# Neighbour layer of a graph network: source matmuls over fifteen of sixteen batches, the loop over pairs written out, products in order of kind

## The chip, the cores and the metric

The kernel runs on one core of a Trainium2 chip. The core has TensorE (PE, matrix products; PEld is its weight load), VectorE (DVE), ScalarE (ACT), GpSimd (POOL) and SyncE (SP, which issues transfers). They run side by side and meet at semaphores. The metric is the device time of one execution in microseconds (us), lower is better. Times of single instructions are given in us or ns.

## The reference, cut to what matters

Four graph layers run over 3125 nodes with 128 features and 103125 edges, with a layer norm and a residual after each:

```python
x = layernorm(x + gcn_two_layers(x))            # stages enc, gcn1, gcn2 of the kernel
x = layernorm(x + neighbour(x))                 # stages self and neigh
x = layernorm(x + five_edge_layers(x))          # stages edge0 to edge4
x = layernorm(x + product_messages(x))          # stage last, then a gather over the edges
```

The neighbour layer, in which most of the change lies, is:

```python
msg       = feat[edge_src] * edge_weight[:, None]
neigh_sum = segment_sum(msg, edge_dst)
h_neigh   = (neigh_sum / max(deg, 1)[:, None]) @ W_neigh.T
rst       = feat @ W_self.T + b_self + h_neigh
```

Every other layer is a sum over neighbours, then a product with a 128x128 weight matrix plus a bias term. The bias term is scaled per node, so it is an outer product of a row of per-node numbers with the bias (53 rows in the edge layers, where edge features come in too).

## The kernel before, in words

The nodes are 25 tiles of 128. The kernel is written by hand, one program per engine; each engine runs its own list in order and waits on semaphores.

**Spreads and products.** In `gcn1`, `gcn2` and `edge0` to `edge4` the 25 tiles are handled in seven chunks (six of four tiles, one of one tile). For each chunk TensorE does a spread (`spread`, L1616: 75 matmuls of 512 columns against the adjacency matrix `A8`), ScalarE copies the sum out, and TensorE then does that chunk's product (`product(k)`), one chunk behind: for each tile i of the chunk one f32 matmul with the weight matrix (L1554, 128 rows) and right behind it the f32 bias matmul into the same 128 columns (L1559 with one row in gcn1 and gcn2, L1556 with one row in self, L1561 with 53 rows in the edge layers). A stage `last` has a product without a bias. In the profile one f32 matmul of this kind is two records.

**The neighbour layer.** The sums weighted by edge can't use the shared adjacency matrix, so a weighted one is built, two tiles of destinations (a pair, q = 0 to 12) at a time. A pair has sixteen batches of eight columns (the last pair eight batches). For each batch DVE builds one-hot operands (L765, L760, L938; two buffers, so DVE may be at most two batches ahead of TensorE), ScalarE builds the rest of them (`low_hots`, L1296, L1300), and TensorE multiplies them (`group`, L1679: 48 small matmuls for each batch). ScalarE copies each two batches out (`from_group`, L1279). When a pair's sixteen batches are built, its source matmuls can run: 25 source tiles by two destination tiles, 50 f32 matmuls (`neigh`, L1713), into a bank cleared by L1503. They are dealt out behind the batches of the next pair by `sources(g, b)`, numbered s = 2g + b - 1: `turns = 2 * n_g - 3` gives s = 0 to 12, so batch 0 has none, batches 1 to 13 have two source tiles each (the last of them one), and batches 14 and 15 none. At the end of the pair ScalarE copies the sum out (`sums_out`, L1339) and TensorE multiplies it with the weights (`neigh_product`, L1727, two tiles). DVE adds the result of the pair before to X after each pair (`take`, L823, L865, L868).

TensorE's program runs pairs 1 to 10 as a hardware loop of five turns, two pairs in its body, and then pairs 11 and 12 written out; ScalarE's program has the same shape. DVE's program has the pairs written out, with a short inner loop. Pair 0 is built beside the self layer, whose seven chunks each take a transpose (L1572) and a product with bias (L1556).

Of the kernel before, what the change touches and what calls it, by code (L numbers as in the profile page):

```python
# [25 lines left out]
P = 128  # L26
# [14 lines left out]
PAIRS = (NT + 1) // 2  # L41
# [75 lines left out]
def quick_program(nc, a, out, verdict, sems):  # L117
    with ExitStack() as ctx:
# [10 lines left out]
        ident, ones, iota = (const[:, i * P:(i + 1) * P] for i in range(3))  # L129
# [4 lines left out]
        PTc = sb("PTc", [P, 2, CH * P])  # L134
        W = sb("W", [P, 11, P])
        WEDGE = sb("WEDGE", [KA, 5, P])
# [70 lines left out]
        bias = big[0:1, 11800:11800 + 4 * P].rearrange("p (r f) -> p r f", r=4)  # L207

        sq_row = big[0:1, 4500:4500 + NP]
# [4 lines left out]
        AUG = big[0:KA, 0:NP]  # L214
# [134 lines left out]
        slot = [(k - first_item["edge0"] if k >= first_item["edge0"] else place[k]) % 2 for k, it in enumerate(items)]  # L349
# [21 lines left out]
        def z_bank(k):  # L371
            return ps[:, 2 + slot[k], :]
# [802 lines left out]
        def _(act):  # L1175
# [91 lines left out]
            for m in range(10):  # L1267
                half, k = m // 5, m % 5
                if m == 5:
                    root_of()  # L1270
                w = (8 if half == 0 else PAIRS - 8) * P
                act.wait_ge(turn_ready, m + 1)
                to = lists[:, k, half * 8 * P:half * 8 * P + w]
# [16 lines left out]
            def low_hots(k, b, m, ca):  # L1290


                act.wait_ge(hot_used, k + 1)
                act.wait_ge(low_ready, k + 1)
                for c in range(ca):
                    ins = act.activation(squares[:, c * P:(c + 1) * P], iota_b[:, :], ACT.Square,  # L1296
                                         bias=minus_low[:, bass.ds(m * ca + c, 1)])
                ins.then_inc(squared, 1)
                act.wait_ge(squared, k + 1)
                act.activation(hot_low[:, b, (CB - ca) * P:], squares[:, 0:ca * P], ACT.Relu, bias=ones[:, 0:1],  # L1300
                               scale=-1.0).then_inc(low_ready, 1)
# [4 lines left out]
            for m in range(NBAT):  # L1306
                q, c = m // (P // CB), m % (P // CB) * CB
# [27 lines left out]
            def sums_out(q, par, w):  # L1335

                act.wait_ge(p_ready, q + (k0 + 1))
                act.wait_ge(z_ready, q + (k0 - 1))
                act.copy(PTc[:, par, 0:w * P], p_bank(k0 + par)[:, 0:w * P]).then_inc(pt_ready, 1)  # L1339

            def pair_out(q, par, follow, last=False, first=False):

                n_g = CLAST // CG if last else P // CG
                for g in range(n_g):
                    if follow and g == n_g - 1:
                        sums_out(q - 1, 1 - par, 2)
                    if not (last and g == n_g - 1):
                        for b in range(2):
                            m = q * (P // CB) + (2 * g + 2 + b)
                            low_hots(m, b, m, CA_WEIGHT)  # L1350
                    act.wait_ge(hot_used, q * (P // CB) + (2 * g + 2 + 2))
                    from_group(g % 2, AW[:, 2 * par, :, g * CG:(g + 1) * CG], AW[:, 2 * par + 1, :, g * CG:(g + 1) * CG])
                    if first and g < item_count["self"]:
                        move(first_item["self"] + g)
# [3 lines left out]
            low_hots(1, 1, 1, CA_WEIGHT)  # L1358
            pair_out(0, 0, False, first=True)

            with act.Fori(0, (PAIRS - 1) // 2 - 1) as i:
                pair_out(i * 2 + 1, 1, True)
                pair_out(i * 2 + 2, 0, True)
            pair_out(PAIRS - 2, 1, True)
            pair_out(PAIRS - 1, 0, True, last=True)
            sums_out(PAIRS - 1, 0, NT - 2 * (PAIRS - 1))
            root_of()
            def step_parts(k):
# [7 lines left out]
            for j in range(NT):  # L1376
                ins = act.activation(T[:, j, :], X[:, j, :], ACT.Identity, scale=t_scale[:, j:j + 1], bias=t_shift[:, j:j + 1])
# [117 lines left out]
        def _(pe):  # L1495
            mm = pe.matmul
# [11 lines left out]
            for i in range(BLOCKS):  # L1508
                pe.wait_ge(past_ready, i + 1)
                for j in range(NT):  # L1510
                    ins = mm(ps[:, 0, j:j + 1], past[:, i % 3, j * P:(j + 1) * P], ones_b[0:NU, :],
                             start=False, stop=False, skip_group_check=True)
                ins.then_inc(past_used, 1)

            for a_i in (1, 0):
                pe.wait_ge(pos_ready, 2 - a_i)
                by_tile = pos_f[:, a_i, :].rearrange("p (c t) -> p t c", t=U)
                for t in range(U):
                    ins = pe.transpose(ps[:, 4 + 2 * a_i + t // 4, (t % 4) * P:(t % 4) * P + NU], by_tile[:, t, :],
                                       ident[0:NU, 0:NU])  # L1520
# [13 lines left out]
            def product(k):  # L1534

                st, c, w, _ = items[k]
                pe.wait_ge(pt_ready, k + 1)
                if before(k) is not None:
                    pe.wait_ge(*z_taken(before(k)))
                if st == "edge0":  # L1540
                    pe.wait_ge(aug_rows, 64)
                    pe.wait_ge(aug_ready, min(place[k] + 2, 7))
                if st == "enc":
                    mm(z_bank(k)[:, 0:w * P], W[:, 0, :], PTc[:, slot[k], 0:w * P], start=True, stop=True).then_inc(z_ready, 1)
                    return
                for i in range(w):
                    to = z_bank(k)[:, i * P:(i + 1) * P]
                    rows_in = PTc[:, slot[k], i * P:(i + 1) * P]
                    nodes = slice((c + i) * P, (c + i + 1) * P)
                    wi = {"gcn1": 1, "gcn2": 2, "neigh": 3, "self": 10, "last": 9}.get(st)  # L1550
                    if wi is None:
                        wi = 4 + int(st[4:])
                    alone = st in ("neigh", "last")
                    ins = mm(to, rows_in, W[:, wi, :], start=True, stop=alone)  # L1554
                    if st == "self":
                        ins = mm(to, ones[0:1, :], bias[:, 3, :], start=False, stop=True)  # L1556
                    elif st in ("gcn1", "gcn2"):

                        ins = mm(to, sq_row[:, nodes], bias[:, wi, :], start=False, stop=True)  # L1559
                    elif not alone:  # L1560
                        ins = mm(to, AUG[:, nodes], WEDGE[:, wi - 4, :], start=False, stop=True)  # L1561
                ins.then_inc(z_ready, 1)

            def buffers_free(k):
# [91 lines left out]
            for m in range(10):  # L1656
                half, k = m // 5, m % 5
# [4 lines left out]
                for q in range(8 * half, min(8 * half + 8, PAIRS)):  # L1662
                    ins = pe.transpose(psb[:, 4 + m % 4, (q % 8) * P:(q % 8 + 1) * P],
                                       flat[:, k, 2 * q:2 * q + 2, :].rearrange("p j s -> p (j s)"), ident_b[:, :])
# [44 lines left out]
            def neigh(par, w, js):  # L1709

                for j in js:
                    for i in range(w):
                        ins = mm(p_bank(k0 + par)[:, i * P:(i + 1) * P], T[:, j, :], AW[:, 2 * par + i, j, :],  # L1713
                                 start=False, stop=False, skip_group_check=True)
                return ins
# [7 lines left out]
            def neigh_product(q, par, w):  # L1723
                pe.wait_ge(pt_ready, q + (k0 + 1))
                pe.wait_ge(z_free_dve, q + (z_taken(k0 - 1)[1] - 1))
                for i in range(w):
                    ins = mm(z_bank(k0 + par)[:, i * P:(i + 1) * P], PTc[:, par, i * P:(i + 1) * P], W[:, 3, :],  # L1727
                             start=True, stop=True)
                ins.then_inc(z_ready, 1)

            def pair_groups(q, par, follow, n_g=P // CG):

                turns = 2 * n_g - 3

                def sources(g, b):
                    s = 2 * g + b - 1
                    if not follow or not 0 <= s < turns:
                        return
                    if s == 0:
                        neigh_start(q - 1, 1 - par)  # L1740
                    upto = -(-NT * (s + 1) // turns)
                    ins = neigh(1 - par, 2, range(-(-NT * s // turns), upto))
                    if upto == NT:
                        ins.then_inc(p_ready, 1)

                for g in range(n_g):
                    group(g % 2, q * (P // CB) + (2 * g + 1), q * (P // CG) + (g + 1), (1, 2, 3), lambda b: sources(g, b))
                if follow:
                    neigh_product(q - 1, 1 - par, 2)

            pe.wait_ge(x_ready, 2)
            k_self = first_item["self"]
# [5 lines left out]
                    product(k_self + g - 1)  # L1758
            pe.wait_ge(pt_ready, k0)
            pe.wait_ge(*z_taken(k0 - 1))  # L1760
            with pe.Fori(0, (PAIRS - 1) // 2 - 1) as i:
                pair_groups(i * 2 + 1, 1, True)
                pair_groups(i * 2 + 2, 0, True)
            pair_groups(PAIRS - 2, 1, True)
            pair_groups(PAIRS - 1, 0, True, CLAST // CG)
            w_last = NT - 2 * (PAIRS - 1)
            neigh_start(PAIRS - 1, 0, last=True)
            neigh(0, w_last, range(NT)).then_inc(p_ready, 1)
            neigh_product(PAIRS - 1, 0, w_last)


# [711 lines left out]
```

## Time and profile before

| what | value |
|---|---|
| median of 3 runs | 2716.4 us (2709.49 to 2718.62) |
| the profiled execution, its own time | 2721.43 us |
| its span, first to last instruction | 2719.4 us |
| PE busy | 2435.8 us, 90% of the span |
| DVE busy | 1716.2 us, 63% |
| ACT busy | 759.1 us, 28% |
| mean granted TensorE clock | 0.893 of full speed |

Busy shares are means over stages with different limits: the self layer lies at about 638 to 686 us, pairs 1 to 11 of the neighbour layer at 688 to 1070, the edge layers from 1119, the last gather from 1793 to the end. A granted clock of 1.00 is 2.4 GHz and 0.50 is 1.2 GHz.

### The profile page before, as it was taken

To read this page: it belongs to the slowest core of one execution; us is meant where nothing else is said; L and a number is where in the kernel's file an instruction comes from. 1 tells how busy PE (TensorE), PEld (TensorE's weight loads), DVE (VectorE), ACT (ScalarE), POOL (GpSimd) and SP (SyncE) were. 2 spreads that over 40 slices of the span, in tenths; PEclk is the share of its full clock that TensorE was granted. 3 is DMA by queue.
4 is the path that set the end of the run, shared out by engine and by line. 5 is a ranking of instruction groups with operands and counts; after the bars stand their busy time and mean duration, and the time that the engine had idled before them with its cause. 6 is when DMAs were issued, how large, how long until landed. Compare 5 with 4: busy or idle time off the path is not lost.

```text
span 2719.4 us, 73148 instructions
## 1 busy us (share of the span) xinstructions
PE 2435.8 (90%) x30307; PEld 1862.6 (68%) x30307; DVE 1716.2 (63%) x3020; ACT 759.1 (28%) x1777; POOL 705.2 (26%) x736
## 2 busy tenths in 40 slices
PE   4499899887988888799999999969999999999997
PEld 3488554446877777444554545559999899989996
DVE  8999646886888898777010101257766676767764
ACT  2355573004766676433220101020000000000000
POOL 3000000000000000000000000037777777777774
PEclk9555799995877788899999999989999999999998
DMA  5200002571000000111000000012222222222221
GB/s 152 51 0 0 16 1 69 171 138 33 4 4 4 4 4 4 33 38 31 2 1 0 1 1 1 8 47 60 60 60 61 60 63 60 64 65 59 64 61 47
DMA packets 98619, 108.75 MB, mean 40 GB/s; under 512 B 37503, under 2 KB 71460, under 8 KB 98136
## 3 DMA queue, kind: packets, MB, share of 16 engines
q1 hardware_dynamic: 74173, 54.13, 7.7%
q0 software_dynamic: 24224, 51.30, 7.3%
q8 instruction: 184, 3.01, 0.5%
q14 instruction: 38, 0.31, 0.0%
HBM read 99.60 MB, written 8.14 MB: 40 GB/s over the span
## 4 chain that ended last, share of the span: by engine, by line
PE 56%; DVE 15%; POOL 12%; issue 11%; DMA 2%; SPq 1%; DVEq 1%; ACT 1%; POOLq 0%; ACTq 0%
PE quick_ps L1616 23%; POOL quick_big L580 12%; PE quick_ps L1814 7%; PE quick_ps L1713 4%; PE quick_ps L1860 3%; PE quick_ps L1849 3%; PE quick_ps L1691 3%; PE quick_ps L1554 3%; PE quick_ps L1679 2%; DVE quick_hot_high L938 2%; PE quick_ps L1561 2%; DVE quick_hot_high L765 1%; SPq L396 1%; PE quick_ps L1594 1%; DMA quick_big<-quick_low 1%
## 5 line engine op out<-in xcount | busy, mean ns | idle before, releaser
L580 POOL DMA_INDIRECT quick_big<-quick_table,quick_idx x707 | 677.7, 959 | 1942.8 <-DMA quick_table<-quick_T 1724.1
L1616 PE MATMUL quick_ps<-quick_A,quick_T 128*128 128x512 fp8e4 (+1 forms) x2625 | 549.0, 360 | 10.3 <-DVE quick_T L809 10.3
L1814 PE MATMUL quick_ps<-quick_T,quick_A 128*128 128x128 bf16 x7575 | 476.7, 220 | 7.6 <-DVEq L1101 7.6
L1814 PEld LDWEIGHTS quick_ps<-quick_T,quick_A 128*128 128x128 bf16 x7575 | 453.5, 99 | 11.4 <-DVEq L1101 7.8
L1078 DVE TENSOR_TENSOR quick_A<-quick_ps,quick_node_id 128x640 bf16<-128x640 f32 x505 | 378.7, 817 | 32.7 <-PE quick_ps L1808 28.3
L1616 PEld LDWEIGHTS quick_ps<-quick_A,quick_T 128*128 128x128 bf16 x2625 | 218.4, 100 | 243.9 <-issue 26.3
L1849 PE MATMUL quick_ps<-quick_big 128*128 128x128 f32 x1616 | 228.9, 285 | 28.4 <-DVE quick_big L1122 27.4
L1122 DVE TENSOR_TENSOR quick_big<-quick_big,quick_ps 128x512 f32<-128x512 f32 x202 | 138.9, 687 | 172.0 <-PE quick_ps L1849 163.4
L1679 PE MATMUL quick_ps<-quick_hot_high,quick_hot_low 64*128 64x25 bf16 x9600 | 158.6, 174 | 72.8 <-DVE quick_hot_high L938 48.0
L1849 PEld LDWEIGHTS quick_ps<-quick_big 128*128 128x128 f32 x1616 | 197.8, 193 | 37.3 <-DVE quick_big L1122 36.4
L1713 PE MATMUL quick_ps<-quick_big,quick_T 128*128 128x128 f32 x1250 | 211.6, 322 | 0.0
L1679 PEld LDWEIGHTS quick_ps<-quick_hot_high,quick_hot_low 64*128 64x128 bf16 x9600 | 139.1, 96 | 101.6 <-issue 73.1
L1860 PE MATMUL quick_ps<-quick_big 128*128 128x76 f32 x1616 | 204.5, 280 | 0.0
L1471 ACT COPY quick_big<-quick_ps 128x128 f32<-128x128 f32 x101 | 26.9, 266 | 631.4 <-PE quick_ps L1814 580.0
L1616 PE MATMUL quick_ps<-quick_A,quick_big 128*128 128x512 fp8e4 (+1 forms) x1050 | 201.5, 353 | 0.0
L1187 ACT COPY quick_PTc<-quick_ps 128x512 f32<-128x512 f32 (+1 forms) x70 | 37.9, 542 | 575.4 <-PE quick_ps L1616 567.4
L1860 PEld LDWEIGHTS quick_ps<-quick_big 128*128 128x128 f32 x1616 | 189.9, 193 | 6.6
L760 DVE TENSOR_TENSOR quick_hot_low<-quick_iota_b,quick_T 128x768 bf16<-128x768 bf16 x200 | 190.4, 952 | 0.0
L1713 PEld LDWEIGHTS quick_ps<-quick_big,quick_T 128*128 128x128 f32 x1250 | 180.2, 223 | 9.8 <-issue 5.5
L1296 ACT ACTIVATE quick_T<-quick_iota_b,quick_T 128x128 bf16<-128x128 bf16 x400 | 139.1, 397 | 138.1 <-PE quick_ps L1679 135.2
L1616 PEld LDWEIGHTS quick_ps<-quick_A,quick_big 128*128 128x128 bf16 x1050 | 91.2, 98 | 106.0 <-issue 1.6
L938 DVE TENSOR_TENSOR quick_hot_high<-quick_hot_high,quick_T 128x600 bf16<-128x600 bf16 x200 | 155.4, 777 | 0.0
(221 smaller groups left out, 2636.9 us busy)
## 6 DMA issues: line engine op xcount, KB each, us to landing
quick_big<-quick_low SPq DMA_DIRECT2D x101, 256.0 KB, 3.8
quick_big<-quick_table,quick_idx POOLq DMA_INDIRECT x707
quick_big<-in_edge_attr_dram SPq DMA_DIRECT2D x50, 128.0 KB
quick_big<-in_edge_attr_dram SPq DMA_DIRECT2D x100, 64.0 KB
quick_wlist<-quick_big SPq DMA_DIRECT2D x1, 2080.0 KB, 7.5
quick_T<-quick_wlist SPq DMA_DIRECT2D x1, 2080.0 KB, 12.5
quick_table<-quick_T SPq DMA_DIRECT2D x6, 256.0 KB, 2.3
out_dram<-quick_X SPq DMA_DIRECT2D x6, 256.0 KB
```

Of the source, the lines that this page charges most:

```text
L580: pool.indirect_dma_start(out=out_of(r, t), out_offset=None, in_=table[:, :], in_offset=bass.IndirectOffsetOnAxis(ap=idx[:, r, t:t + 1], a ...
L760: return tt(hot_low[:, b, 0:n_c * P].rearrange("p (c l) -> p c l", c=n_c), iota_b[:, :].unsqueeze(1).broadcast_to([P, n_c, P]), wide(lists ...
L938: tt(hot_high[:, b, 1:4, :].rearrange("p k (c j) -> p k c j", c=CB), hot_high[:, b, 0:1, :].rearrange("p k (c j) -> p k c j", c=CB).broadc ...
L1078: ins = tt(hot_src[:, r, j:j + GT, :], ps[:, 5, 0:P].unsqueeze(1).broadcast_to([P, GT, P]), wide(node_id[:, j:j + GT], P), ALU.is_equal)
L1122: tt(sl, sl, ps[:, 7, :].rearrange("p (t f) -> p t f", t=4), ALU.mult).then_inc(msg_ready, 1)
L1296: ins = act.activation(squares[:, c * P:(c + 1) * P], iota_b[:, :], ACT.Square, bias=minus_low[:, bass.ds(m * ca + c, 1)])
L1616: ins = mm(p_bank(k)[:, 0:wide_n], parts[:, j, part, :], A8[:, j, c * P:c * P + wide_n], start=(j == 0 and part == 0), stop=(j == NT - 1 a ...
L1679: ins = mm(ps[:, 4 + 2 * g + h, at:at + NT], hot_low[sl, b, c * P:(c + 1) * P], hot_high[sl, b, part, c * NT:(c + 1) * NT], start=(n_p == ...
L1713: ins = mm(p_bank(k0 + par)[:, i * P:(i + 1) * P], T[:, j, :], AW[:, 2 * par + i, j, :], start=False, stop=False, skip_group_check=True)
L1814: ins = mm(ps[:, 6, 0:P], hot_src[:, r, j, :], T3[:, j, k, :], start=(j == 0 and k == 0), stop=(j == NT - 1 and k == 2))
L1849: ins = mm(ps[:, 7, t * P:(t + 1) * P], ea_t[:, r, :], EWB[:, 4 * h + t, :], start=True, stop=True)
L1860: ins = mm(ps[:, b % 2, bass.ds(col, WIN)], G[:, r, t, :], hot_d[:, r, t, :], start=False, stop=False, skip_group_check=True)
```

## The change

Three edits, on TensorE and ScalarE alone.

1. `turns` becomes `2 * n_g - 1`: s runs from 0 to 14, so the 25 source tiles go behind batches 1 to 15, in the pattern two, two, one. In the last pair they go behind batches 1 to 7 instead of 1 to 5. The sum is then finished behind the pair's last batch, two batches later than before, and ScalarE's `sums_out` and TensorE's `neigh_product` of that pair move into the pair after: the copy behind the first low one-hots of that pair, the product behind its fourth batch.
2. TensorE's loop over pairs 1 to 10 is written out as Python, one copy of the code for each pair. ScalarE's loop stays, shifted by one pair.
3. In `product` the bias matmuls of a chunk's tiles come first, one after the other, and then the weight matmuls, one after the other. The first bias matmul alone starts the bank; the others add.

```diff
-                    if follow and g == n_g - 1:
-                        sums_out(q - 1, 1 - par, 2)
...
+                    if follow and g == 0:
+                        sums_out(q - 2, par, 2)
...
-            with act.Fori(0, (PAIRS - 1) // 2 - 1) as i:
-                pair_out(i * 2 + 1, 1, True)
+            pair_out(1, 1, False)
+            with act.Fori(0, (PAIRS - 3) // 2) as i:
                 pair_out(i * 2 + 2, 0, True)
-            pair_out(PAIRS - 2, 1, True)
+                pair_out(i * 2 + 3, 1, True)
             pair_out(PAIRS - 1, 0, True, last=True)
+            sums_out(PAIRS - 2, 1, 2)
...
                 for i in range(w):
                     to = z_bank(k)[:, i * P:(i + 1) * P]
-                    ins = mm(to, rows_in, W[:, wi, :], start=True, stop=alone)
                     if st == "self":
-                        ins = mm(to, ones[0:1, :], bias[:, 3, :], start=False, stop=True)
+                        mm(to, ones[0:1, :], bias[:, 3, :], start=i == 0, stop=False, skip_group_check=True)
...
                     elif not alone:
-                        ins = mm(to, AUG[:, nodes], WEDGE[:, wi - 4, :], start=False, stop=True)
+                        mm(to, AUG[:, nodes], WEDGE[:, wi - 4, :], start=i == 0, stop=False,
+                           skip_group_check=True)
+                for i in range(w):
+                    ins = mm(z_bank(k)[:, i * P:(i + 1) * P], PTc[:, slot[k], i * P:(i + 1) * P], W[:, wi, :],
+                             start=alone, stop=True, skip_group_check=not alone)
...
-                turns = 2 * n_g - 3
+                turns = 2 * n_g - 1
...
-                if follow:
-                    neigh_product(q - 1, 1 - par, 2)
+                    if follow and g == 1:
+                        neigh_product(q - 2, par, 2)
...
-            with pe.Fori(0, (PAIRS - 1) // 2 - 1) as i:
-                pair_groups(i * 2 + 1, 1, True)
-                pair_groups(i * 2 + 2, 0, True)
-            pair_groups(PAIRS - 2, 1, True)
+            pair_groups(1, 1, False)
+            for q in range(2, PAIRS - 1):
+                pair_groups(q, q % 2, True)
             pair_groups(PAIRS - 1, 0, True, CLAST // CG)
...
+            neigh_product(PAIRS - 2, 1, 2)
```

## Rows read from the trace of the kernel before

**Rows 1.** Busy time by stretch: length, PE, PEld, DVE, ACT, POOL, PEclk, DMA.

```profile
306.00:432.00 126.00, 125.19 (x625) 63.37 (x625) 55.03 (x42) 88.04 (x91) 0.00 (x0) 0.95 0.02 5
688.00:1070.00 382.00, 326.06 (x9609) 290.84 (x9611) 341.46 (x589) 276.83 (x715) 0.00 (x0) 0.80 0.02 4
1304.00:1793.00 489.00, 486.06 (x2577) 251.31 (x2575) 53.60 (x171) 75.93 (x197) 0.00 (x0) 1.00 0.01 4
```

**Rows 2.** Groups of instructions, DVE, 686 to 1070 us.

```profile
L765 DVE TENSOR_TENSOR quick_hot_high<-quick_iota_b,quick_T 128x200 bf16<-128x200 bf16 x178 | 64.5, 362 | 39.9 <-PE quick_ps L1679 39.1
```

**Rows 3.** Timeline, DVE, from the eighth batch of pair three.

```profile
772.99 0.78 DVE L938 TENSOR_TENSOR quick_hot_high<-quick_hot_high,quick_T 128x600 bf16<-128x600 bf16 x1
...
774.83 0.78 DVE L938 TENSOR_TENSOR quick_hot_high<-quick_hot_high,quick_T 128x600 bf16<-128x600 bf16 x1
```

**Rows 4.** Groups, DVE, pairs three, five, seven and nine.

```profile
L765 DVE TENSOR_TENSOR quick_hot_high<-quick_iota_b,quick_T 128x200 bf16<-128x200 bf16 x15 | 5.4, 361 | 6.5 <-PE quick_ps L1679 6.5
...
L765 DVE TENSOR_TENSOR quick_hot_high<-quick_iota_b,quick_T 128x200 bf16<-128x200 bf16 x15 | 5.4, 363 | 6.1 <-PE quick_ps L1679 6.1
...
L765 DVE TENSOR_TENSOR quick_hot_high<-quick_iota_b,quick_T 128x200 bf16<-128x200 bf16 x15 | 5.4, 363 | 6.2 <-PE quick_ps L1679 6.2
...
L765 DVE TENSOR_TENSOR quick_hot_high<-quick_iota_b,quick_T 128x200 bf16<-128x200 bf16 x15 | 5.4, 362 | 4.6 <-PE quick_ps L1679 4.6
```

**Rows 5.** Timeline, PE, start of pair three.

```profile
754.86 0.94 PE L1679 MATMUL quick_ps<-quick_hot_high,quick_hot_low 64*128 64x25 bf16 x56 [4.56 <-DVE quick_hot_high L938]
757.99 0.74 PE L1679 MATMUL quick_ps<-quick_hot_high,quick_hot_low 64*128 64x25 bf16 x40 [2.19 <-issue]
...
759.19 2.08 PE L1713 MATMUL quick_ps<-quick_big,quick_T 128*128 128x128 f32 x8
761.20 0.83 PE L1679 MATMUL quick_ps<-quick_hot_high,quick_hot_low 64*128 64x25 bf16 x48
...
769.03 0.77 PE L1679 MATMUL quick_ps<-quick_hot_high,quick_hot_low 64*128 64x25 bf16 x48
769.74 1.16 PE L1713 MATMUL quick_ps<-quick_big,quick_T 128*128 128x128 f32 x8
```

**Rows 6.** Busy time and granted clock, around pair four.

```profile
790.00:792.00 2.00, 0.89 (x51) 0.79 (x53) 2.00 (x4) 1.22 (x4) 0.00 (x0) 0.50 0.00 0
...
802.00:804.00 2.00, 2.00 (x57) 1.85 (x57) 1.71 (x3) 0.97 (x3) 0.00 (x0) 0.85 0.00 0
```

**Rows 7.** DMA queues, 688 to 1070 us: packets, MB, share.

```profile
q8 instruction: 85, 1.39, 1.6%
```

**Rows 8.** Timeline, PE, start of pair eleven.

```profile
1035.90 0.83 PE L1679 MATMUL quick_ps<-quick_hot_high,quick_hot_low 64*128 64x25 bf16 x48 [1.88 <-DVE quick_hot_high L938]
```

**Rows 9.** Timeline, PE, one product of an edge layer.

```profile
1355.75 0.38 PE L1554 MATMUL quick_ps<-quick_W,quick_PTc 128*128 128x128 f32 x2
1356.06 0.48 PE L1561 MATMUL quick_ps<-quick_WEDGE,quick_big 53*128 53x128 f32 x2
...
1358.98 16.36 PE L1616 MATMUL quick_ps<-quick_A,quick_big 128*128 128x512 fp8e4 x75
```

**Rows 10.** Timeline, PE, one product of the last layer.

```profile
1736.75 1.05 PE L1554 MATMUL quick_ps<-quick_W,quick_PTc 128*128 128x128 f32 x8
1737.64 0.60 PE L1572 MATMUL quick_ps<-quick_const,quick_X 128*128 128x128 f32 x4
```

**Rows 11.** Timeline, PE, four one-row matmuls of 512 columns.

```profile
1099.82 1.03 PE L1503 MATMUL quick_ps<-quick_zero_b 1*128 1x512 bf16 x4
```

**Rows 12.** Timeline, PE, one product of the self layer.

```profile
646.07 0.63 PE L1554 MATMUL quick_ps<-quick_W,quick_PTc 128*128 128x128 f32 x2
...
651.70 1.47 PE L1679 MATMUL quick_ps<-quick_hot_high,quick_hot_low 64*128 64x25 bf16 x96
```

**Rows 13.** Groups of instructions, DVE, stage gcn2.

```profile
L834 DVE TENSOR_SCALAR quick_hot_low<-quick_big,quick_const 128x1024 bf16<-128x1024 bf16 x99 | 41.4, 449 | 28.8 <-PE quick_ps L1582 24.7 <-DMA quick_big<-quick_low 4.0
```

**Rows 14.** Timeline, DVE, a wait in edge0.

```profile
1185.64 0.42 DVE L976 TENSOR_TENSOR quick_big<-quick_big,quick_dis_e 128x256 f32<-128x256 f32 x1 [5.66 <-PE quick_ps L1594]
```

More of the change, by code:

```diff
@@ L1545, in product @@
                     return
+                wi = {"gcn1": 1, "gcn2": 2, "neigh": 3, "self": 10, "last": 9}.get(st)
+                if wi is None:
+                    wi = 4 + int(st[4:])
+                alone = st in ("neigh", "last")
                 for i in range(w):
                     to = z_bank(k)[:, i * P:(i + 1) * P]
-                    rows_in = PTc[:, slot[k], i * P:(i + 1) * P]
                     nodes = slice((c + i) * P, (c + i + 1) * P)
[L1550 to L1553, printed above, removed]
-                    ins = mm(to, rows_in, W[:, wi, :], start=True, stop=alone)
                     if st == "self":
-                        ins = mm(to, ones[0:1, :], bias[:, 3, :], start=False, stop=True)
+                        mm(to, ones[0:1, :], bias[:, 3, :], start=i == 0, stop=False, skip_group_check=True)
                     elif st in ("gcn1", "gcn2"):
-                        ins = mm(to, sq_row[:, nodes], bias[:, wi, :], start=False, stop=True)
+                        mm(to, sq_row[:, nodes], bias[:, wi, :], start=i == 0, stop=False, skip_group_check=True)
                     elif not alone:
-                        ins = mm(to, AUG[:, nodes], WEDGE[:, wi - 4, :], start=False, stop=True)
+                        mm(to, AUG[:, nodes], WEDGE[:, wi - 4, :], start=i == 0, stop=False,
[3 more added lines that the diff above has]
+                             start=alone, stop=True, skip_group_check=not alone)
                 ins.then_inc(z_ready, 1)
@@ L1731, in pair_groups @@
             def pair_groups(q, par, follow, n_g=P // CG):
-                turns = 2 * n_g - 3
+                turns = 2 * n_g - 1
                 def sources(g, b):
                     s = 2 * g + b - 1
-                    if not follow or not 0 <= s < turns:
+                    if s < 0:
                         return
```

## Prediction, made before the changed kernel was timed

> **What bounds the kernel now.** I read the table by stretch first, since TensorE's 90% is a mean over stages with different limits. In gcn1 (from 306 us) and from 1304 to 1793 us TensorE is busy 125.19 of 126.00 and 486.06 of 489.00 us: there each microsecond taken from TensorE is one off the end [rows 1]. In pairs 1 to 11 of the neighbour layer it is busy 326.06 of 382.00 us at a mean clock of 0.80, and DVE 341.46 [rows 1]. The DVE timeline says what a batch costs there: in the undisturbed part one starts every 774.83 - 772.99 = 1.84 us with no gap [rows 3]. So DVE sets the pace, and what lies above it is DVE waiting for TensorE: 39.1 us in all, all in front of L765, the first instruction of a batch [rows 2].
>
> Two things make TensorE late. The groups of DVE by pair show the first: pairs 3, 5, 7 and 9 alone, those behind a turn of the loop, hold 6.5 + 6.1 + 6.2 + 4.6 = 23.4 of the 39.1 us [rows 4]. The timeline of TensorE shows where: at the start of pair 3 it stands 4.56 us before the first batch and 2.19 us more inside the second, the latter with nothing to wait for but its own instructions [rows 5]. Pair 11, written out already, begins after 1.88 us of waiting for DVE and has no such second stop [rows 8]. The second is the clock: after the batches without sources it is at 0.50, 1.2 GHz (790 to 792 us), and it comes back only within 802 to 804, where it is 0.85 [rows 6]. At 1.2 GHz a batch is 0.76 us of groups and 2.00 of sources, 2.76 against DVE's 1.84; at 2.4 GHz it is 0.71 + 1.09 = 1.80 (761.20 is 2.01 after 759.19, and 769.74 is 0.71 after 769.03) [rows 5].
>
> **The change, part by part.**
>
> *The loop written out.* The four turns of the loop go, and pairs 3, 5, 7 and 9 become like the others. These hold 39.1 - 23.4 = 15.7 us of waits in seven pairs, 2.2 each. 23.4 - 4 x 2.2 = 14.6 us; I take 14, since the stop inside the second batch may partly come back elsewhere. Written-out code must be fetched, but the loop's was fetched too: the instruction queue moved 85 packets in this stretch [rows 7], about one for each 226 of the 19,200 records of PE and PEld [rows 1], so its load does not grow. ScalarE's loop stays. Its turn is covered by the 4.56 us today [rows 5], and from then on by TensorE's wait of about 1.9 us before a pair [rows 8] and the two batches that ScalarE is ahead. Without that cover it would cost up to about 2 us a turn, 8 in all.
>
> *Sources over fifteen batches.* The work is the same, 50 f32 matmuls a pair. What changes is the low stretch: one batch without sources in a row instead of three. The clock will, I think, still fall: around the boundary DVE's `take` still separates two batches, and TensorE still has a batch with 0.7 us of work in that gap. At 1.2 GHz each batch with one source tile takes 0.76 + 1.00 = 1.76 us instead of 2.76, so it saves about 1.0 us of lateness; but the product, two matmuls of 0.50, now stands behind the fourth batch, in the slow part, where before it stood in a gap. Nearly even. Bounds: 24.5 us if no wait is left (39.1 - 14.6), and -11 if the product delays each of eleven pairs by 1 us. I take +4, near the middle of what is nearest: the clock rows, which show no reason for it to stay up.
>
> *Products by kind, at 2.4 GHz.* A product of four tiles lasts from 1355.75 to 1358.98, 3.23 us; seven of its eight steps are (1358.98 - 1356.06) / 7 = 0.42 us [rows 9]. Four weight matmuls without bias in between, the product of `last`, take 1737.64 - 1736.75 = 0.89, 0.22 each [rows 10]. So alternating costs 0.20 a step. In the new order two steps change kind and six don't: 2 x 0.42 + 6 x 0.22 = 2.16, a gain of 1.07. The one-tile chunk has the same two changes of kind as before and gains nothing. Six products each of gcn1, edge1, edge2, edge3 and edge4 lie where TensorE is full [rows 1]: 30 x 1.07 = 32.1 us. In gcn2 and edge0 DVE's chain paces too, but it waits for TensorE around products (24.7 us in gcn2 [rows 13]; 5.66 at one product of edge0 [rows 14]), so a shorter product reaches it in part: two of six at the stage's end in full (2.1 us), four at 0.8 (3.2 us), 5.3 each, 10.6 together (0 to 12.8).
>
> *The same in self, at 1.2 GHz.* A product there takes 651.70 - 646.07 = 5.63 us, 0.70 a step [rows 12]; matmuls of one kind at this clock take 2.01 / 4 = 0.50 [rows 5]. 2 x 0.70 + 6 x 0.50 = 4.40, a gain of 1.23, six times 7.4 us.
>
> No row shows a chain of small-row f32 matmuls of 128 columns, so their 0.22 is the open price. From below it is 0.22 like the weight matmuls, from above 0.42 as when alternating. The nearest row, four one-row matmuls of 512 columns, has them overlapped (1.03 us for four, whose columns alone need 4 x 0.21) [rows 11]; I take the low end. The Trainium skill, "TensorE: Matmul & The Clock Gate", section The mechanism, speaks against it: it says that a weight load overlaps a running matmul only where the two use different row groups, and these all use the same one. By it the three following bias steps would stay at 0.42, and the time would be that of the first rival below. The four weight matmuls at 0.22, all on the same rows, don't agree with so strict a reading [rows 10].
>
> *The end of the layer.* The product of pair 11 now stands behind the last sources, and DVE's `take` of it in front of the last one: about 1 us lost.
>
> Sum: 14 + 4 + 32.1 + 10.6 + 7.4 - 1 = 67.1 us. The profiled execution took 2721.43, so it would take 2654; the median of the runs is 5.0 us below it, so 2716.4 - 67 = 2649.
>
> **The rivals.**
>
> *Small-row chains don't overlap* (15%). Each product of four gains 3 x 0.20 = 0.6 less, about 0.5 left where 1.07 was: 0.6 x 30, the same share of 10.6 (6), and 3 x 0.20 x 6 = 3.6 in self go, 28 us together: 2677. For it: nothing in the trace shows such a chain at 128 columns. Against: rows 10 and 11.
>
> *The clock stays up between pairs* (10%). Then nothing is left of DVE's waits, 39.1 instead of 18: 2628. For it: only one batch without sources. Against: it fell in a gap where TensorE stood for only about two microseconds at a time [rows 6, 8].
>
> *The clock stays down in the neighbour layer* (9%), since a batch with one source tile loads TensorE less. A pair then takes 16 x 0.76 + 50 x 0.50 + 0.5 for clearing + 1.0 for the product = 38.7 us on TensorE, against 382 / 11 = 34.7 today [rows 1]: 4.0 x 11 = 44 lost instead of 18 gained, 2711. Against: the first four batches and the product between them are as dense as today's.
>
> *Code arrives late* (4%), the one that ends slower. If TensorE stops at each block of written-out code as it does in the second batch after a turn, 2.19 us [rows 5], 85 times [rows 7], half of it seen by DVE, 93 us are lost against 67 gained: 2742. It decides from 75 / 85 = 0.9 us for each block. Against: pair 11 is written out and starts clean [rows 8].
>
> *Order of kind does nothing* (2%): only the neighbour terms stay, 2699. Against: rows 9 and 10.
>
> **How the numbers follow.** My own case has 60% and gives 2649. The range 2618 to 2684 takes in the first two rivals and the bounds of gcn2 and edge0, and leaves out the last three, 15% with what lies beside the ends. About 0.3%, 8 us, is what a measurement can tell from no change: faster 60 + 15 + 10 + 2 and half of the 9, 0.91; same 0.05; slower 0.04.
>
> **What would show it.** In the changed profile: no stop of PE for its own instructions at every second pair; L765's idle time near 21 us instead of 39.1, the clock still at 0.50 at the start of pairs; products of four tiles in about 2.2 us on the edge layers and 4.4 in self; periods of edge1 to edge3 shorter by 1.07 a chunk. I am wrong if the bias matmuls still take 0.42 behind each other, if the clock stays at one level through a pair, or if PE shows many short stops in the written-out code.

## The result, and the profile after

The changed kernel takes 2630.6 us (median of 4, 2626.42 to 2639.49), the kernel before 2715.3 (median of 4): a ratio of 0.9691, 95% interval 0.9669 to 0.9712. 84.7 us are gone, where 67 were forecast. The profiled execution took 2630.01 us with a span of 2626.9, against 2721.43 and 2719.4. So the two profiles lie 92.5 us apart in span; the profile of before was 6 us above its median.

I first read both traces in the same places: gcn1, gcn2, self (to the first clearing of a source bank), pairs 1 to 11 (to the twelfth clearing), edge0, and edge1 to edge4 with `last`. Columns as in [rows 1]; the granted clock is the third from the end. Before:

```profile
306.81:433.93 127.12, 125.27 (x625) 63.36 (x626) 55.32 (x42) 89.00 (x96) 0.00 (x0) 0.94 0.02 5
433.93:631.16 197.23, 158.34 (x1434) 82.31 (x1435) 158.06 (x423) 13.27 (x26) 0.00 (x0) 0.91 0.57 138
631.16:690.72 59.56, 54.35 (x989) 42.08 (x990) 36.88 (x60) 29.59 (x74) 0.00 (x0) 0.50 0.01 2
690.72:1072.47 381.75, 325.98 (x9610) 290.74 (x9604) 341.21 (x589) 276.83 (x715) 0.00 (x0) 0.80 0.02 4
...
1119.27:1302.09 182.82, 172.61 (x1369) 85.63 (x1369) 135.99 (x266) 60.14 (x139) 0.00 (x0) 0.98 0.11 32
1302.09:1793.15 491.06, 487.97 (x2582) 252.05 (x2582) 53.60 (x171) 77.85 (x202) 0.00 (x0) 1.00 0.01 4
```

After:

```profile
306.65:423.48 116.83, 114.77 (x625) 58.03 (x626) 55.33 (x42) 88.91 (x96) 0.00 (x0) 0.98 0.02 5
423.48:615.14 191.66, 146.83 (x1433) 78.16 (x1434) 158.63 (x423) 12.41 (x25) 0.00 (x0) 0.93 0.62 142
615.14:654.91 39.77, 34.60 (x990) 30.30 (x990) 36.16 (x59) 30.48 (x77) 0.00 (x0) 0.76 0.01 3
654.91:1017.16 362.25, 323.18 (x9604) 286.88 (x9599) 340.17 (x589) 276.84 (x714) 0.00 (x0) 0.88 0.02 4
...
1064.08:1237.42 173.34, 163.12 (x1368) 82.31 (x1369) 135.96 (x266) 60.14 (x139) 0.00 (x0) 0.99 0.12 34
1237.42:1701.77 464.35, 461.45 (x2584) 240.03 (x2581) 53.79 (x171) 77.89 (x202) 0.00 (x0) 1.00 0.01 4
```

The lengths give the ledger: gcn1 10.3 us, gcn2 5.6, self 19.8, pairs 1 to 11 19.5, edge0 9.5, edge1 to edge4 26.7, and 1.1 in what is left. The third line is the surprise: self is a third shorter, and its mean clock is 0.76 instead of 0.50. It was costed as a layer that stays at 1.2 GHz. Self and the pairs together give 39.3 of the 92.5 us, so more than half of the gain lies outside the neighbour layer.

A product of four tiles in an edge layer is now two lines of the timeline, eight records of bias and eight of weights (to be held against [rows 9]). It takes 1422.40 - 1420.32 = 2.08 us instead of 3.23:

```profile
1420.32 1.16 PE L1559 MATMUL quick_ps<-quick_WEDGE,quick_big 53*128 53x128 f32 x8
1421.40 1.16 PE L1562 MATMUL quick_ps<-quick_W,quick_PTc 128*128 128x128 f32 x8
1422.40 7.93 PE L1618 MATMUL quick_ps<-quick_A,quick_T 128*128 128x512 fp8e4 x36
```

In self (against [rows 12]) the first product takes 626.18 - 622.17 = 4.01 us, the second 630.36 - 628.18 = 2.18, where each of the six took 5.63:

```profile
622.17 2.07 PE L1555 MATMUL quick_ps<-quick_big,quick_const 1*128 1x128 f32 x8
624.18 2.08 PE L1562 MATMUL quick_ps<-quick_W,quick_PTc 128*128 128x128 f32 x8
...
626.18 1.47 PE L1681 MATMUL quick_ps<-quick_hot_high,quick_hot_low 64*128 64x25 bf16 x96
...
628.18 1.15 PE L1555 MATMUL quick_ps<-quick_big,quick_const 1*128 1x128 f32 x8
629.27 1.16 PE L1562 MATMUL quick_ps<-quick_W,quick_PTc 128*128 128x128 f32 x8
630.36 1.38 PE L1681 MATMUL quick_ps<-quick_hot_high,quick_hot_low 64*128 64x25 bf16 x96
```

In pairs 1 to 11, DVE still waits for TensorE, half as long (against [rows 2]):

```profile
L765 DVE TENSOR_TENSOR quick_hot_high<-quick_iota_b,quick_T 128x200 bf16<-128x200 bf16 x176 | 63.7, 362 | 21.4 <-PE quick_ps L1681 20.3
```

The stops of 4.56 and 2.19 us at every second pair [rows 5] are gone. Every pair now starts as pair 11 did [rows 8]; here pair 4, timeline of TensorE:

```profile
747.62 0.71 PE L1715 MATMUL quick_ps<-quick_big,quick_T 128*128 128x128 f32 x4
750.29 0.81 PE L1681 MATMUL quick_ps<-quick_hot_high,quick_hot_low 64*128 64x25 bf16 x48 [1.95 <-ACT quick_big L1279]
752.08 0.83 PE L1681 MATMUL quick_ps<-quick_hot_high,quick_hot_low 64*128 64x25 bf16 x48 [0.98 <-DVE quick_hot_high L938]
```

The first row puts the wait down to ScalarE's copy L1279, but that had ended at 749.87 us. What ended 0.1 us before TensorE's batch is DVE's L938 of that batch (750.19), which came late because of DVE's `take` (L823, L865, L868, from 746.78 to 748.19):

```profile
746.78 0.60 DVE L823 SCALAR_TENSOR_TENSOR quick_X<-quick_ps,quick_deg,quick_X 128x128 f32<-128x128 f32 x2
749.00 0.87 ACT L1279 COPY quick_big<-quick_ps 128x400 f32<-128x400 f32 x2
749.41 0.78 DVE L938 TENSOR_TENSOR quick_hot_high<-quick_hot_high,quick_T 128x600 bf16<-128x600 bf16 x1
```

And the windows of the same microseconds: the granted clock falls right behind that stop.

```profile
748.00:750.00 2.00, 0.34 (x3) 0.14 (x2) 1.93 (x5) 1.83 (x5) 0.00 (x0) 1.00 0.03 8
750.00:752.00 2.00, 0.81 (x48) 0.73 (x48) 2.00 (x5) 0.70 (x3) 0.00 (x0) 0.63 0.00 0
752.00:754.00 2.00, 1.92 (x52) 1.45 (x53) 2.00 (x5) 1.39 (x4) 0.00 (x0) 0.50 0.00 0
```

### The profile page after: what moved, and what is told of

It is laid out like the page before. It is cut to its first block, busy times and chain, and to the rows that moved or that the text cites. A ratio compares the mean times of both kernels' runs of the same rounds, so it can differ in the third digit from the quotient of the medians.

```text
span 2626.9 us, 72957 instructions
## 1 busy us (share of the span) xinstructions
PE 2352.3 (90%) x30307; PEld 1820.1 (69%) x30307; DVE 1713.9 (65%) x3020; ACT 759.6 (29%) x1777; POOL 705.0 (27%) x736
## 4 chain that ended last, share of the span: by engine, by line
PE 58%; POOL 13%; DVE 12%; issue 9%; DMA 3%; SPq 1%; ACT 1%; DVEq 1%; another core or an unknown queue 1%; POOLq 0%; ACTq 0%
PE quick_ps L1618 23%; POOL quick_big L580 13%; PE quick_ps L1715 7%; PE quick_ps L1816 6%; PE quick_ps L1681 5%; PE quick_ps L1693 4%; PE quick_ps L1862 3%; PE quick_ps L1851 3%; PE quick_ps L1562 2%; PE quick_ps L1559 1%; SPq L396 1%; PE quick_ps L1596 1%; DMA quick_big<-quick_low 1%; DVE quick_hot_high L781 1%; DVE quick_hot_high L938 1%
## 5 line engine op out<-in xcount | busy, mean ns | idle before, releaser
L1618 PE MATMUL quick_ps<-quick_A,quick_T 128*128 128x512 fp8e4 (+1 forms) x2625 | 539.4, 355 | 10.5 <-DVE quick_T L809 10.5
L938 DVE TENSOR_TENSOR quick_hot_high<-quick_hot_high,quick_T 128x600 bf16<-128x600 bf16 x200 | 155.4, 777 | 0.0
## 6 DMA issues: line engine op xcount, KB each, us to landing
quick_T<-quick_wlist SPq DMA_DIRECT2D x1, 2080.0 KB, 15.1
```

The costliest lines, as they stand in the source:

```text
L938: tt(hot_high[:, b, 1:4, :].rearrange("p k (c j) -> p k c j", c=CB), hot_high[:, b, 0:1, :].rearrange("p k (c j) -> p k c j", c=CB).broadc ...
L1618: ins = mm(p_bank(k)[:, 0:wide_n], parts[:, j, part, :], A8[:, j, c * P:c * P + wide_n], start=(j == 0 and part == 0), stop=(j == NT - 1 a ...
```

## The experiments

Lengths are read from each run's one profile, between the same instructions as above; gcn is gcn1 and gcn2, edge is edge0 to edge4 with `last` in between. Ratios are to the kernel before, timed on the same chip.

| kernel | median us | ratio, 95% interval | gcn | self | pairs 1-11 | edge |
|---|---|---|---|---|---|---|
| before | 2715.3 | 1 | 324.4 | 59.6 | 381.8 | 673.9 |
| changed | 2630.6 | 0.9691, 0.9669-0.9712 | 308.5 | 39.8 | 362.3 | 637.7 |
| loop_only | 2696.5 | 0.9956, 0.9940-0.9971 | 323.6 | 59.5 | 361.5 | 670.8 |
| sources_undone | 2625.0 | 0.9691, 0.9670-0.9711 | 300.8 | 40.2 | 362.8 | 638.0 |
| loop_kept | 2640.0 | 0.9743, 0.9722-0.9763 | 301.4 | 39.5 | 369.6 | 637.7 |
| kind_only | 2643.6 | 0.9750, 0.9727-0.9773 | 303.9 | 48.3 | 375.7 | 638.5 |
| after_again | 2632.3 | 0.9703, 0.9684-0.9723 | 305.3 | 48.8 | 361.9 | 637.7 |
| sixteen | 2626.2 | 0.9694, 0.9670-0.9718 | 308.5 | 44.5 | 360.2 | 637.7 |
| kinds_cross | 2698.3 | 0.9959, 0.9942-0.9975 | 327.8 | 61.3 | 361.9 | 676.0 |
| rows_same | 2607.4 (one run) | | 297.1 | 38.4 | 371.0 | 625.7 |
| self_kind_only | 2695.9 (one run) | | 319.3 | 42.2 | 379.5 | 673.9 |
| all_rows | 2602.5 | 0.9607, 0.9588-0.9627 | 303.5 | 38.6 | 358.2 | 625.5 |
| filler | 2597.8 | 0.9594, 0.9575-0.9614 | 305.7 | 40.0 | 342.0 | 638.7 |
| best | 2585.1 | 0.9541, 0.9520-0.9563 | 299.3 | 38.2 | 341.1 | 626.5 |

**loop_only.** From the kernel before:

```diff
-            with pe.Fori(0, (PAIRS - 1) // 2 - 1) as i:
-                pair_groups(i * 2 + 1, 1, True)
-                pair_groups(i * 2 + 2, 0, True)
-            pair_groups(PAIRS - 2, 1, True)
+            for q in range(1, PAIRS - 1):
+                pair_groups(q, q % 2, True)
```

> The kernel before with TensorE's loop over pairs written out, and nothing else changed. Theory: the turns' stops are most of the 19.5 us that pairs 1 to 11 became shorter (from the clearing of the first source bank to that of the eleventh: 381.75 us before, 362.25 after), so this kernel takes about 367 there, 14 to 15 us off, and about 2701 us in all; self, gcn and edge layers as before. Rival: spreading the sources is what does it, the loop's stops only come back inside the pair: 377 or more there, 2710 or more in all.

Pairs 1 to 11 took 361.5 us: writing out the loop alone gives all that the whole change gives there. The median of the whole kernel fell 13 us, on the same chip.

**sources_undone.** From the changed kernel:

```diff
-                turns = 2 * n_g - 1
+                turns = 2 * n_g - 3
...
-                    if follow and g == 1:
-                        neigh_product(q - 2, par, 2)
+                if follow:
+                    neigh_product(q - 1, 1 - par, 2)
```

and ScalarE's copy back in its old place.

> The changed kernel with the sources over thirteen batches again, the copy and the product of a pair in their old places; loop written out and products by kind stay. Theory: sources over fifteen batches are worth the rest of the 19.5 us, about 5: 367 us in pairs 1 to 11 (as above) and about 2636 us in all. Rival A: the spreading is worth most of it, 375 and 2644. Rival B: it is worth nothing or costs, 362 or less and 2631 or less.

Rival B. The ratio is that of the changed kernel, 0.9691, and the pairs take 362.8 us. DVE waits 21.9 us in front of L765, against 21.4. The mean clock there is 0.83, against 0.88, so the spreading does give TensorE clock, but no time comes of it.

**loop_kept.** From the changed kernel:

```diff
-            for q in range(2, PAIRS - 1):
-                pair_groups(q, q % 2, True)
+            with pe.Fori(0, (PAIRS - 3) // 2) as i:
+                pair_groups(i * 2 + 2, 0, True)
+                pair_groups(i * 2 + 3, 1, True)
```

> The changed kernel with TensorE's loop kept (pair 1 written out, then five turns of two pairs, then pair 12). Theory: four turns stand between pairs, each stops TensorE for some 2.5 to 5 us at the start of pairs 4, 6, 8 and 10 and once more in the second batch, 14 us in all: about 376 us in pairs 1 to 11 and 2645 us. Rival: with one batch without sources instead of three TensorE is early enough to hide a turn: 366 or less, 2635 or less.

In between: 369.6 us in the pairs, and 0.9743. The turn is there, 4.36 us and 1.46 us long at pair 4:

```profile
739.00 0.71 PE L1715 MATMUL quick_ps<-quick_big,quick_T 128*128 128x128 f32 x4
744.07 1.18 PE L1681 MATMUL quick_ps<-quick_hot_high,quick_hot_low 64*128 64x25 bf16 x74 [4.36 <-DVE quick_hot_high L938]
746.71 0.51 PE L1681 MATMUL quick_ps<-quick_hot_high,quick_hot_low 64*128 64x25 bf16 x22 [1.46 <-issue]
```

kind_only has a loop of five turns too, with the old sources, and 375.7 us. That spreading the sources is worth these 6 us under a loop is not shown: the four kernels with the old loop and the old sources (before, kind_only, rows_same, self_kind_only) scatter from 371.0 to 381.8 us, and the medians of loop_kept and kind_only, on one chip, lie 3.6 us apart with intervals that overlap.

**kind_only.** The kernel before with the new order in `product`, and nothing else of the diff.

> The kernel before with the products by kind and nothing else changed. Theory: all that the changed kernel gained outside pairs 1 to 11 comes from this (10.3 us in gcn1, 5.6 in gcn2, 19.6 in self, 9.5 in edge0, 26.7 in edge1 to edge4, 72 together), with TensorE's clock at 2.4 GHz through most of self: 381 us in pairs 1 to 11 as before, and about 2715 - 70 = 2645 us in all. Rival: the clock in gcn1 and in self rose by chance or with another part of the change; then 6.4 in gcn1 and 7.4 in self are left, some 17 us less: 2662 us.

2643.6 us, 66 us less than the kernel before on that chip. The order of the products is four fifths of the change. In self the clock rose here too, but only behind the fifth product, where the changed kernel has one slow product in front of the rise; hence 48.3 us. When it rises differs between executions: the changed kernel, run again, has 48.8.

**after_again** and **sixteen.** The changed kernel once more, and beside it:

```diff
-                turns = 2 * n_g - 1
+                turns = 2 * n_g if n_g == P // CG else 2 * n_g - 1
...
                     if s < 0:
+                        if follow:
+                            neigh(par, 2, range(-(-NT * 15 // 16), NT)).then_inc(p_ready, 1)
                         return
```

> The changed kernel itself, beside the others of this chip. It stood at 0.9691 of the kernel before. Sources over thirteen batches gave the same ratio, 0.9691, on another chip; if spreading them is worth nothing, this one comes to 0.969 again, and pairs 1 to 11 to 362 us within 2.

> The changed kernel with the source tiles over sixteen batches: the last tile of a pair goes behind batch 0 of the pair after the next, where no sources stood. Theory, from thirteen batches being as fast as fifteen (362.83 and 362.25 us in pairs 1 to 11): what is late at the start of a pair is set by the granted clock falling in the gaps around DVE's take, and one more half microsecond of work there doesn't hold it: 362 within 3 us, the same total as the changed kernel. Rival: the one batch without sources is what lets the clock fall; then the clock stays up between pairs and the waits of about 2 us a pair go: 345 us, and 15 us less in all.

0.9703 and 361.9 us; 0.9694 and 360.2 us. How the sources are dealt out doesn't decide, neither over thirteen, fifteen nor sixteen batches.

**kinds_cross** and **rows_same** separate two reasons for the 0.42 us of a step: that the rows change, or that the columns are those just written.

```diff
+                for n in range(2 * w):
+                    i = (n // 2 + (2 if n % 2 else 0)) % w
```

This is the order of kinds_cross (odd n: the weight matmul of tile i, even n: its bias matmul). In rows_same, made from the kernel before, the weight matmul stands a second time in place of each of the three kinds of bias, which it leaves out:

```diff
-                        ins = mm(to, AUG[:, nodes], WEDGE[:, wi - 4, :], start=False, stop=True)
+                        ins = mm(to, rows_in, W[:, wi, :], start=False, stop=True)
```

> The changed kernel with the products in the order bias 0, weight 2, bias 1, weight 3, bias 2, weight 0, bias 3, weight 1: the kinds alternate, but no matmul follows one that wrote the same columns. Theory: a step costs 0.42 us because the number of rows changes, so a product of four is back at 3.2 us, edge2 takes 119 us instead of 112.9 (118 to 120), self stays at 1.2 GHz, and the kernel takes about 2690 us. Rival: the step costs 0.42 because the second matmul adds to the columns that the first one has just written; then this order is as fast as that by kind, 2.1 us and 2630 us.

> The kernel before in its alternating order, but each bias matmul replaced by the tile's weight matmul a second time, 128 rows (the bias terms are left out, the products are doubled). All eight matmuls of a product have 128 rows now, and each second one adds to the columns just written. Theory (the change of rows costs): eight steps of 0.22 to 0.27 us at 2.4 GHz, a product of four in 1.8 to 2.2 us and edge2 in about 113 us. Rival (the same columns cost): 3.2 us, and 119 us as before.

The rows decide. With kinds alternating over different tiles edge2 took 119.8 us, and a step 0.41 to 0.42:

```profile
1438.49 0.48 PE L1564 MATMUL quick_ps<-quick_WEDGE,quick_big 53*128 53x128 f32 x2
1438.90 0.49 PE L1557 MATMUL quick_ps<-quick_W,quick_PTc 128*128 128x128 f32 x2
```

With 128 rows throughout, in the old order and on the same columns, a step is 0.22 us, a product 1429.04 - 1427.26 = 1.78, and edge2 took 110.2:

```profile
1427.26 0.38 PE L1554 MATMUL quick_ps<-quick_W,quick_PTc 128*128 128x128 f32 x2
1427.48 0.39 PE L1561 MATMUL quick_ps<-quick_W,quick_PTc 128*128 128x128 f32 x2
...
1429.04 1.24 PE L1616 MATMUL quick_ps<-quick_A,quick_T 128*128 128x512 fp8e4 x5
```

The Trainium skill, "TensorEngine Tiling (Array Packing)", section Key Properties, says that a change of the tiling mode drains TensorE, without a price. The trace agrees, if 1, 53 and 128 rows count as different modes: 0.42 - 0.22 = 0.20 us a change.

rows_same shows one thing more. In self it keeps the old alternating order, and yet the clock rises towards the end of the first product: the layer takes 38.4 us at a mean clock of 0.81, and five of its six products of four tiles 1.88 us.

```profile
602.08:640.48 38.40, 31.00 (x990) 28.62 (x990) 36.06 (x60) 30.43 (x77) 0.00 (x0) 0.81 0.02 3
```

**self_kind_only.** The kernel before with the new order for `st == "self"` alone.

> The kernel before with the products by kind in the self layer alone. Theory: the clock rises there because of the order in that layer itself: from the first batch of self to the first clearing of a source bank 38 to 49 us, as in the four kernels by kind, instead of 59.5, and windows of clock 1.00. Rival: it is what gcn1 and gcn2 leave behind; then the clock stays at 0.50 and only the shorter products are left, 59.5 - 6 x 1.6 = 50 us.

42.2 us, and the clock rises. The windows of that layer, first and second half:

```profile
623.30:643.30 20.00, 18.22 (x436) 15.78 (x437) 15.63 (x26) 13.23 (x34) 0.00 (x0) 0.53 0.01 3
643.30:665.52 22.22, 18.75 (x557) 16.47 (x555) 20.80 (x35) 17.28 (x44) 0.00 (x0) 0.86 0.01 3
```

So it is the order in the layer itself. In the three kernels that alternate one-row bias and 128-row weight matmuls there (before, loop_only, kinds_cross) the mean clock is 0.50 from end to end. rows_same alternates too, with 128 rows throughout, and there the clock rises. So neither the one-row matmuls alone (by kind they are all there) nor the order alone keeps it at 0.50, but the two together.

**all_rows.** From the changed kernel; the two regions are also cleared at the start, and `sq_rows` is filled by one broadcast transfer:

```diff
-        WEDGE = sb("WEDGE", [KA, 5, P])
+        WEDGE = sb("WEDGE", [P, 5, P])
...
-                        mm(to, ones[0:1, :], bias[:, 3, :], start=i == 0, stop=False, skip_group_check=True)
+                        mm(to, ones, bias_rows[:, 3, :], start=i == 0, stop=False, skip_group_check=True)
...
-                        mm(to, sq_row[:, nodes], bias[:, wi, :], start=i == 0, stop=False, skip_group_check=True)
+                        mm(to, sq_rows[:, nodes], bias_rows[:, wi, :], start=i == 0, stop=False, skip_group_check=True)
...
-                        mm(to, AUG[:, nodes], WEDGE[:, wi - 4, :], start=i == 0, stop=False,
+                        mm(to, big[:, nodes], WEDGE[:, wi - 4, :], start=i == 0, stop=False,
```

> The changed kernel with every bias operand filled up to 128 rows (the bias rows and the edge weights with zeros, the row of node scales repeated), so that all matmuls of a product have 128 rows; the result is the reference's. Theory: only the change of the number of rows costs, so the two steps that are left at 0.42 us go to 0.22: a product of four 1.8 us instead of 2.1, edge0 to edge4 together 626 us instead of 637.7, gcn1 and gcn2 some 5 us less, self no longer: 15 to 20 us less than the changed kernel, about 2612 us, 0.963 of the kernel before. Rival: loading 128 rows of bias instead of 1 or 53 costs what the equal rows save: 2630 us, 0.970.

0.9607, somewhat more than the expected 0.963; edge is 625.5 us, as expected, and a product 1312.47 - 1310.69 = 1.78. This closes what rows_same left open, since here bias and weights are different operands:

```profile
1310.69 1.05 PE L1562 MATMUL quick_ps<-quick_WEDGE,quick_big 128*128 128x128 f32 x8
1311.58 1.06 PE L1565 MATMUL quick_ps<-quick_W,quick_PTc 128*128 128x128 f32 x8
1312.47 9.88 PE L1621 MATMUL quick_ps<-quick_A,quick_big 128*128 128x512 fp8e4 x45
```

**filler.** From sixteen:

```diff
+                if follow and n_g == P // CG:
+                    for i in range(6):
+                        mm(p_bank(k0 + par)[:, 2 * P:3 * P], T[:, 0, :], T[:, 1, :], start=False, stop=False,
+                           skip_group_check=True)
```

> Sources over sixteen batches, and behind the last batch of each pair 2 to 11 six f32 matmuls whose sum is never read (an added load and nothing else): they fill the 1.5 us in which TensorE stands there. Theory: the granted clock falls at the start of a pair because TensorE stands while DVE does its take; with that stop filled it stays at 2.4 GHz, DVE's waits for TensorE go, and pairs 1 to 11 take about 345 us instead of 360.2, although TensorE has 66 more matmuls. Rival: the clock falls at the start of a pair in any case, or the matmuls only make the next batch late: 360 to 370 us.

342.0 us, and 0.9594 where sixteen has 0.9694, 27 us less. The pairs give 18.2 of these; self is 4.5 shorter as well, but its length differs between executions. The added matmuls are 60 (pairs 2 to 11), not the 66 of the text above. TensorE's timeline at the end of a pair: the added matmuls (L1756) stand where it stood still, and the next batch starts on time.

```profile
738.38 1.16 PE L1715 MATMUL quick_ps<-quick_big,quick_T 128*128 128x128 f32 x8
739.38 1.50 PE L1756 MATMUL quick_ps<-quick_T 128*128 128x128 f32 x12
741.05 0.78 PE L1681 MATMUL quick_ps<-quick_hot_high,quick_hot_low 64*128 64x25 bf16 x48 [0.17 <-issue]
```

All of pairs 1 to 11 in one window, mean clock 0.98 instead of 0.88, and DVE busy 337.68 of 341.97 us:

```profile
649.73:991.70 341.97, 316.58 (x9726) 280.89 (x9720) 337.68 (x589) 274.46 (x714) 0.00 (x0) 0.98 0.02 4
```

**best.** all_rows, sixteen and filler in one.

> The three together on the changed kernel: bias operands of 128 rows, sources over sixteen batches, and the six matmuls behind each pair's last batch. Theory: the places don't touch each other, so pairs 1 to 11 take 342 us (358.2 in the kernel with 128 rows alone), edge0 to edge4 626 us, gcn and self as there: 2602.5 - 16 = 2586 us, 0.955 of the kernel before. Rival: the added load lets the clock fall elsewhere or the matmuls stand in the way of the transition to edge0: 2600 us or more, 0.960.

2585.1 us and 0.9541; each part keeps its place. Against all_rows the pairs are 17.1 us shorter and the whole 0.0066, 18 us: what filler showed in the pairs comes out of the total. It is the fastest kernel of this study, 1.5 to 1.7% under the changed one (0.9541 to 0.9691 and 0.9703).

## Why the prediction was right, and where it was off

The time lay in the range: 84.7 us by the medians against 67.1. Alternating rows did cost what was read from the trace, and so, roughly, did the loop. Two things were wrong: the spread sources gave nothing, and the sum took TensorE's clock as given, where the change itself moved it. The second is most of what was gained beyond the forecast. That 2630.6 lies next to the 2628 of the rival "the clock stays up between pairs" is chance: between pairs the clock still falls (0.50 from 752 us); it rose in self.

| step | forecast | measured, us |
|---|---|---|
| loop written out | 14 | in the pairs 20.3 (before to loop_only), 12.9 (kind_only to sources_undone), 7.4 (loop_kept to changed); in the medians of the first two, on one chip, 13.2 and 18.6 |
| sources over fifteen | +4 | 0.6 (sources_undone to changed) |
| by kind, gcn1 and edge1 to edge4 | 32.1 | 10.3 and 26.7 |
| by kind, gcn2 and edge0 | 10.6 (0 to 12.8) | 5.6 and 9.5 |
| by kind, self | 7.4 | 19.8 |
| end of the layer | -1 | -0.1 |

These are single profiles, and some stages scatter. gcn2 took 194.4 to 199.2 us in the four kernels that alternate rows there and 183.9 to 192.0 in the seven with products by kind, so the 5.6 could be anything from 2 to 15. gcn1 of the kernel before (127.1) is 2.3 us longer than in loop_only and self_kind_only (124.8, 124.9), whose products there are the same.

**Self is the mis-sized term.** "The same in self, at 1.2 GHz" took the clock as given. It isn't: by kind TensorE reaches 2.4 GHz in this layer (0.76 on the mean, and self_kind_only shows that nothing else is needed), so most products fall from 5.63 us to 2.18 instead of 4.40. Even the slow ones take 4.01: at 1.2 GHz eight steps of 0.50, the two changes of kind don't show.

**The same happens in small elsewhere.** In the middle of gcn1 the clock falls to 0.50 in or right behind a product in all four kernels that alternate rows there (at 403.2 us before, at 342.0 in loop_only), and in none of the ten others. After, gcn1 has 0.98 instead of 0.94. In edge0 of the kernel before it fell within a product, while TensorE was busy all the time:

```profile
1180.00:1182.00 2.00, 2.00 (x10) 1.42 (x10) 0.00 (x0) 0.43 (x1) 0.00 (x0) 0.87 0.00 0
1182.00:1184.00 2.00, 2.00 (x6) 0.86 (x7) 0.00 (x0) 1.36 (x5) 0.00 (x0) 0.50 0.00 0
```

After, it is 1.00 from 1070 us to the end of that stage. The six products of four tiles took 20.8 us there before (3.23 to 3.79 each) and 12.5 after. So the upper bound for gcn2 and edge0, 12.8, six times 1.07 each, was too low as well: 15.1 was measured. DVE's waits in edge0 shrank with it: L976 waited 29.0 us for TensorE before, 22.4 after.

**The products at 2.4 GHz** are nearly as costed: 2.08 us where 2.16 was forecast. A chunk of edge2 is shorter by 1.07 us, and edge2 and edge3 by 6.41 each, from 119.28 to 112.87. edge1 went from 120.38 to 112.87: it began at 0.50 before.

**The first rival, chains of small rows that don't overlap, is out**: eight records of 53 rows start 1.08 us before the weights. The rule of the Trainium skill cited for it, "TensorE: Matmul & The Clock Gate", section The mechanism, doesn't hold for these chains: they all use the same rows, and the 1.08 us are three steps of 0.22 and one change of 0.42.

**The loop** was right in kind. The four kernels with the old loop and the old sources take 371.0 to 381.8 us in the pairs, though their code there is the same; why stays open, and so the loop's size is known only to that. Code did not arrive late: TensorE's waits for its own instructions in pairs 1 to 11 fell from 10.9 to 4.7 us.

**Sources over fifteen** was a guess between -11 and 24.5, and what it was to cure was seen rightly: the clock still falls between pairs. What it gives is nothing that these runs can tell, and filler shows why. The clock falls behind the stop that DVE's `take` makes, 1.95 us at pair 4, and the batches after it are slow however the sources are dealt out. With that stop filled, 2.8 us of DVE's waiting for TensorE are left of the 18.6 that sixteen has. The rival "the clock stays up between pairs" had about the right price (21 us, filler took 18.2) and the wrong condition. The Trainium skill, "TensorE: Matmul & The Clock Gate", section A second HAM failure mode: psum-queue depth-cycling, tells of a kernel in which short stops between groups of matmuls let the clock swing between its two levels. The trace agrees: 1.00 in front of the stop, 0.50 from 752 us on.

## What to carry to other kernels

Give matmuls that follow each other the same number of rows, in order of kind or filled up with zeros. In f32 matmuls of 128 columns at 2.4 GHz each change of rows costs 0.20 us, half of the step, and in self the alternation also went with a clock that stayed at 1.2 GHz. Where TensorE's rows show 0.50 behind a short regular stop, price the clock as well as the stop, and try a few matmuls without use there: 60 of them took 18 us off the pairs. A term that is costed "at this clock" needs the question whether the change itself moves the clock.

## What the runs showed of the hardware that was not expected

- In self before, TensorE was busy 54.35 of 59.56 us with one-row and 128-row matmuls in turn, and its clock stayed at 0.50. By kind, busy 34.60 of 39.77 us, it rose to 1.00; so it did in rows_same, in the old order with 128 rows throughout, busy 31.00 of 38.40.
- The cost of a step is in the change of rows, not in adding to columns just written: 0.42 against 0.22 us at 2.4 GHz.
- The moment at which the clock rises in self differs between executions of one kernel: self takes 39.8 and 48.8 us in the two profiles of the changed kernel. Its fastest and slowest run lie 18 us apart (2621 and 2639 us, two chips); how much of that comes from here, no profile shows.
- A turn of TensorE's loop stops it longer than DVE's `take` does: 4.36 and 1.46 us at pair 4 of loop_kept, against 1.95. Not all of it reaches the end: four such turns made pairs 1 to 11 7.4 us longer than in the changed kernel.
